# A gated cross-attention and ternary feed-forward kernel: q of five batches and the ternary weights transposed by DMA, weights made ternary by ScalarE, maxima split by TensorE

### Which function is being tuned?

```python
def attention(q, k, v):                        # q: layernorm(x), k = v = ctx_512
    scores = einsum('bkgsd,bktd->bkgst', qh, kh) / sqrt(8)
    weights = softmax(scores, axis=-1)
    return einsum('bkgst,bktd->bkgsd', weights, vh)

def bit_linear(x, w, b):
    gamma_x = clip(max(abs(x), axis=-1), 1e-05, None)
    scale_x = 127.0 / gamma_x
    x_dq = clip(round(x * scale_x), -128.0, 127.0) / scale_x
    gamma_w = clip(mean(abs(w)), 1e-05, None)
    w_dq = clip(round(w / gamma_w), -1.0, 1.0) * gamma_w
    return einsum('bsd,hd->bsh', x_dq, w_dq) + b

x = x + tanh(g_xattn[0]) * attention(layernorm(x), ctx_512, ctx_512)
n = layernorm(x)
hidden = silu(bit_linear(n, gate_w, gate_b)) * bit_linear(n, val_w, val_b)    # 256 -> 1024
x = x + tanh(g_ffn[0]) * bit_linear(hidden, out_w, out_b)                      # 1024 -> 256
```

### What does the change do?

- q of batches 3 to 7 is no longer transposed by TensorE and copied by ScalarE and VectorE: a DMA that transposes, on the queue of SyncE, takes it from `q_nat` to `q_stack` (128x2048 bf16, 512 KB). It is issued in slot k for batch k+2, behind the DMAs of the maxima of batch k-1.
- The rounded weights, which still carry the constant MAGIC, become ternary by ScalarE's Sign with -MAGIC as bias, six passes of 128x1024, in slots 4 to 7. GpSimd's pass to whole numbers is left out. Three DMAs that transpose (512 KB each, on the same queue, in slots 6, 7 and 8) take the place of TensorE's transposes and VectorE's moves out of PSUM.
- The maxima: VectorE only rounds them to bf16; TensorE forms the remainder in PSUM by a matmul of the full maxima with the identity and one of the rounded maxima with the negated identity, and transposes the rounded ones by a third.
- The matmuls on `ones` that only keep TensorE busy change in number: 2, 2, 6 and 2 instead of 2 each behind the four score steps of slot 0, 2 more there, and 2 ahead of the maxima of batches 2 to 6.
- Some small steps of VectorE in slot 7, and one exponential behind it, change places.

```diff
-    Q_AT = (PAIRS - 1, 1)
+    Q_AT, Q_BY_PE = (PAIRS - 1, 1), 3
...
-    WARM = (12, 4, 2)
+    WARM, WARM_FRONT = (12, 4), (2, 2, 6, 2)
     WARM_AT = {(1, 0): 4, (1, 1): 2}
-    WARM_MAX, WARM_MID, WARM_SLOTS = 3, 3, (1, 2)
+    WARM_MAX, WARM_TURN, WARM_MID, WARM_SLOTS = 3, 2, 3, (1, 2)
...
     ROUND_AT = {2: (0,), 3: (1,), 6: (2,)}
-    WHOLE_AT = {2: (0,), 4: (1,), 6: (2,)}
+    SIGN_AT = {(4, 1): (0, 0), (5, 1): (0, 1), (6, 1): (1, 0), (6, 2): (1, 1), (7, 1): (2, 0), (7, 2): (2, 1)}
+    MOVE_AT = {6: 0, 7: 1, 8: 2}
...
+        max_high = sb("max_high", [P, 2, 2 * PG], BF16)
...
+        minus_b = sb("minus_b", [P, P], BF16)
...
-        gvT = sb("gvT", [P, 2, KC, NB, P], BF16)
+        gvT = sb("gvT", [P, 2, NB, KC, P], BF16)
...
-        w_at = {(3, 6): 0, (4, 6): 1, (5, 6): 2, (6, 6): 3, (7, 6): 4, (8, 4): 5}
+        w_at = {}
...
                 fills.append(("s", k, p))
-                if p == Q_AT[k > 0] and k + 1 < B:
+                if p == Q_AT[k > 0] and k + 1 < Q_BY_PE:
                     fills.append(("q", k + 1, 0))
...
+
+        def in_count(b):
+
+            return 16 * len(range(b, Q_BY_PE - 1, -2))
...
                     sp.wait_ge(misc_free, free_after(turn_no[("max", b)] + 1))
-                    for e in range(2):
-                        row = e * HALF_ROWS + STACK
-                        sp.dma_start(q_stack[row:row + MP, b, :],
-                                     max_T[e * MP * PG:(e + 1) * MP * PG, b % 2, :]).then_inc(max_out[b % 2], 16)
+                    for part in range(MP):
+                        row = STACK + part
+                        sp.dma_start(q_stack[row:row + HALF_ROWS + 1:HALF_ROWS, b, :],
+                                     max_T[part * 2 * PG:(part + 1) * 2 * PG, b % 2, :]).then_inc(max_out[b % 2], 16)
+                b = k + 2
+                if Q_BY_PE <= b < B:
+                    sp.wait_ge(q_split, 5 * b)
+                    sp.dma_start(q_stack[:, b, :].rearrange("p (h s) -> p h s", s=S), q_nat[:, b % 2].rearrange("s h c d -> s (h c d)"),
+                                 transpose=True).then_inc(q_in[b % 2], 16)
+                if k in MOVE_AT:
+                    i = MOVE_AT[k]
+                    sp.wait_ge(w_signed, 2 * (i + 1))
+                    dst = outT[:].rearrange("p r (c e) -> p (r c) e", c=KC) if i == 2 else gvT[:, i].rearrange("p r c h -> p (r c) h")
+                    sp.dma_start(dst, w_int[i][:], transpose=True).then_inc(w_done[i], 16)
                 if k == 7:
...
                     pool.wait_ge(q_split, done + 1)
-                    if b >= 2:
+                    if b >= Q_BY_PE + 2:
+                        pool.wait_ge(q_in[b % 2], in_count(b - 2))
+                    elif b >= 2:
                         pool.wait_ge(q_tr, 2 * (b - 1))
...
-
-            def whole_weights(i, half):
...
                         round_weights(i, half)
-                for i in WHOLE_AT.get(k, ()):
-                    for half in range(2):
-                        whole_weights(i, half)
                 if k == 4:
...
                         act.wait_ge(max_out[s], 32 * (n // 2))
-                    last = nc.scalar.activation(max_T[:, s, :], misc_b[0:2 * MP * PG, 0:S], ACT.Copy)
+                    last = nc.scalar.activation(max_T[:, s, :], misc[0:2 * MP * PG, 0:S], ACT.Copy)
                 elif kind == "xq":
...
+
+            def sign_weights(i, half):
+
+                cols = slice(half * RH, (half + 1) * RH)
+                act.wait_ge(w_rounded, 2 * i + half + 1)
+                src, dst = w_sb[i][:, cols], w_int[i][:, cols]
+                if i == 2:
+                    src = src.rearrange("p (h r) -> p r h", r=NB)
+                    dst = w_int[2][:].rearrange("p (r c h) -> p c r h", r=NB, c=KC)[:, half]
+                nc.scalar.activation(dst, src, ACT.Sign, bias=minus_magic[:]).then_inc(w_signed, 1)
...
             act.dma_start(ctx_sb[:], ctx_kv.rearrange("b t c -> t b c")).then_inc(ctx_in, 16)
+            act.wait_ge(const_done, 2)
+            nc.scalar.activation(minus_b[:], ident_b[:], ACT.Copy, scale=-1.0).then_inc(minus_done, 1)
             keys(0)
...
                             exps(*scores_at(k, u))
-                    if p == Q_AT[k > 0] and k + 1 < B:
+                    if p == Q_AT[k > 0] and k + 1 < Q_BY_PE:
                         queries(k + 1)
...
                         sum_weights(*SUM_AT[k, p])
+                    if (k, p) in SIGN_AT:
+                        sign_weights(*SIGN_AT[k, p])
                     if (k, p) == (1, 1):
...
             exps(B - 2, 4)
+            exps(B - 2, 5)
             evacuate(("max", B - 1))
-            exps(B - 2, 5)
             outputs_out(B - 3)
...
                 if p == 0 and b >= 2:
-                    dve.wait_ge(max_step, 2 * (b - 1))
+                    dve.wait_ge(misc_full, turn_no[("max", b - 2)] + 1)
                 at = 2 * (fill_no["s", b, p] % 2)
...
-            def split_max(b, i):
...
-            def move_weights(n):
...
+            def high_max(b):
+
+                dve.wait_ge(a_free, PAIRS * (b + 1))
+                if b >= 2:
+                    dve.wait_ge(misc_full, turn_no[("max", b - 2)] + 1)
+                nc.vector.tensor_reduce(max_high[:, b % 2], neg_max[:, b % 2].unsqueeze(2), AX.X, ALU.max).then_inc(max_step, 1)
...
-                if 1 <= k and k + 1 < B:
+                if 1 <= k and k + 1 < Q_BY_PE:
                     queries(k + 1)
...
                 x_scales(x_b, 6)
-                if x_batch(k - 4) is not None:
-                    stats2_of(x_batch(k - 4), 0)
-                if pair and k:
-                    stats1_of(2 * pair + 1, 0)
-                x_scales(x_b, 7)
-                if x_batch(k - 4) is not None:
-                    stats2_of(x_batch(k - 4), 1)
-                if pair and k:
-                    stats1_of(2 * pair + 1, 1)
-                if turns[k][6] and turns[k][6][0] == "w":
-                    move_weights(turns[k][6][1])
+                if k < B - 1:
+                    if x_batch(k - 4) is not None:
+                        stats2_of(x_batch(k - 4), 0)
+                    if pair and k:
+                        stats1_of(2 * pair + 1, 0)
+                    x_scales(x_b, 7)
+                    if x_batch(k - 4) is not None:
+                        stats2_of(x_batch(k - 4), 1)
+                    if pair and k:
+                        stats1_of(2 * pair + 1, 1)
                 row_max(k, 3)
                 weights_step(k, 3)
-                split_max(k, 0)
-                split_max(k, 1)
+                high_max(k)
                 if k == 0:
...
                 weights_step(k, 4)
+                if k == B - 1:
+                    stats2_of(3, 0)
+                    x_scales(2, 7)
+                    stats2_of(3, 1)
...
             stats2_of(5, 1)
-            move_weights(WUNITS - 1)
             outputs_in(6)
...
                     pe.wait_ge(misc_free, free_after(n))
-                    if order[n - 1][0] == "w":
-                        pe.wait_ge(w_done, order[n - 1][1] + 1)
...
                 elif kind == "max":
-                    if n < 2:
-                        keep_warm(7, WARM_MAX)
-                    pe.wait_ge(max_step, 2 * (n + 1))
-                    last = nc.tensor.transpose(misc_b[0:2 * MP * PG, 0:S], max_parts[:, s].rearrange("s e i g -> s (e i g)"), ident_b[:])
-                elif kind == "w":
...
+                    if n < B - 1:
+                        keep_warm(7, WARM_MAX if n < 2 else WARM_TURN)
+                    if n == 0:
+                        pe.wait_ge(minus_done, 1)
+                    pe.wait_ge(a_free, PAIRS * (n + 1))
+                    nc.tensor.matmul(misc[2 * PG:4 * PG, 0:S], neg_max[:, s], ident[:], start=True, stop=False)
+                    pe.wait_ge(max_step, n + 1)
+                    nc.tensor.matmul(misc[2 * PG:4 * PG, 0:S], max_high[:, s], minus_b[:], start=False, stop=True)
+                    last = nc.tensor.matmul(misc[0:2 * PG, 0:S], max_high[:, s], ident_b[:], start=True, stop=True)
                 elif kind == "xq":
...
                 pe.wait_ge(k_ready, b // 2 + 1)
-                pe.wait_ge((q_low, q_high)[p // 2], b + 1)
+                if b < Q_BY_PE:
+                    pe.wait_ge((q_low, q_high)[p // 2], b + 1)
+                else:
+                    pe.wait_ge(q_in[b % 2], in_count(b))
                 fill_ready(("s", b, p))
...
                     pe.wait_ge(a_free, PAIRS * B)
-                    pe.wait_ge(w_done, 2 * WU)
+                    pe.wait_ge(w_done[0], 16)
+                    pe.wait_ge(w_done[1], 16)
                     pe.wait_ge(b_rows, 96)
...
                 for c in range(KC):
-                    nc.tensor.matmul(ps[:, bank, :], xqT[:, t, c, :], gvT[:, which, c, half * HB:(half + 1) * HB, :],
+                    nc.tensor.matmul(ps[:, bank, :], xqT[:, t, c, :], gvT[:, which, half * HB:(half + 1) * HB, c, :],
```

(23 more changed lines are left out.)

### Where does the old version spend its time?

The page is one execution under the profiler, slowest core; times in us unless marked ns, Lnnn a source line. Parts: engine busy times, 40 slices in busy tenths (PEclk is TensorE's granted clock), DMA queues, the critical chain, the costliest instruction groups (busy, mean ns, idle before and its releaser), DMA issues.

```text
span 132.4 us, 3185 instructions
## 1 busy us (share of the span) xinstructions
PE 115.4 (87%) x1055; PEld 65.7 (50%) x1059; DVE 109.2 (82%) x260; ACT 91.0 (69%) x180; POOL 100.8 (76%) x173
## 2 busy tenths in 40 slices
PE   3988599799989989798996997989999999897881
PEld 3966487575454444453543353342335455453770
DVE  5988995768887869999799987796899897879951
ACT  3056516999889777876974767789599768967310
POOL 7328898989988994999849986788485899599600
PEclk9999959999999999999999679999999999999999
DMA  5669920000000000000000000000000001110112
GB/s 104 144 272 413 389 72 2 2 7 5 0 5 10 0 10 0 1 3 0 10 0 0 7 11 0 5 2 2 0 7 0 0 0 40 40 35 10 65 56 79
DMA packets 5241, 5.99 MB, mean 45 GB/s; under 512 B 2538, under 2 KB 4714, under 8 KB 4970
## 3 DMA queue, kind: packets, MB, share of 16 engines
q1 hardware_dynamic: 4042, 5.41, 11.7%
q10 hardware_dynamic: 1184, 0.39, 1.2%
HBM read 4.60 MB, written 1.05 MB: 43 GB/s over the span
## 4 chain that ended last, share of the span: by engine, by line
PE 42%; DVE 18%; ACT 15%; POOL 9%; issue 8%; DMA 4%; SPq 1%; ACTq 0%; POOLq 0%; DVEq 0%
PE ps L1252 8%; PE ps L1231 7%; DVE neg_max L821 6%; PE ps L1298 5%; ACT probs L590 5%; PE ps L1292 5%; PE ps L1214 4%; PE ps L1258 3%; DMA ctx_sb<-in_ctx 3%; PE ps L1190 2%; ACT q_stack L609 2%; ACT hqT L734 2%; PE ps L1202 2%; PE ps L1238 2%; PE ps L1269 2%
## 5 line engine op out<-in xcount | busy, mean ns | idle before, releaser
L821 DVE TENSOR_REDUCE neg_max<-ps 128x8 f32<-128x1024 f32 x32 | 38.8, 1216 | 7.1 <-PE ps L1202 7.0
L590 ACT ACTIVATE probs<-ps 128x512 f32<-128x512 f32 x64 | 35.7, 603 | 5.0 <-PE ps L1214 4.1
L1214 PE MATMUL ps<-q_stack,k_stack 50*128 50x512 bf16 x64 | 19.7, 392 | 3.0 <-ACT probs L590 1.5
L1298 PE MATMUL ps<-ones 128*128 128x128 f32 x106 | 17.8, 321 | 2.1 <-POOL ident_b L309 2.1
L1231 PE MATMUL ps<-probs,v_tiles 128*32 128x512 f32 x128 | 17.9, 632 | 0.0
L1298 PEld LDWEIGHTS ps<-ones 128*128 128x128 f32 x106 | 15.6, 227 | 3.2 <-POOL ident_b L309 2.1
L1252 PE MATMUL ps<-gvT,xqT 128*128 128x512 bf16 x60 | 16.5, 380 | 0.8 <-ACT gate L597 0.6
L1202 PEld LDWEIGHTS ps<-k_stack,q_stack 48*128 48x128 bf16 x256 | 9.1, 98 | 14.7 <-issue 13.7
L1202 PE MATMUL ps<-k_stack,q_stack 48*128 48x128 bf16 x256 | 14.4, 226 | 2.1 <-DVE neg_max L821 1.3
L917 DVE TENSOR_TENSOR w_sb<-gate,ps 128x512 f32<-128x512 f32 x16 | 10.8, 676 | 3.2 <-ACT gate L597 3.1
L734 ACT ACTIVATE hqT<-ps 128x512 bf16<-128x512 bf16 x15 | 8.2, 593 | 7.3 <-PE ps L1269 7.3
(11 more groups left out here) (129 smaller groups left out, 238.3 us busy)
## 6 DMA issues: line engine op xcount, KB each, us to landing
w_sb<-in_L_ffn_gate_w SPq DMA_DIRECT2D x1, 1024.0 KB, 9.5
w_sb<-in_L_ffn_val_w SPq DMA_DIRECT2D x1, 1024.0 KB, 12.5
w_sb<-in_L_ffn_out_w SPq DMA_DIRECT2D x1, 1024.0 KB, 11.8
out<-y SPq DMA_DIRECT2D x7, 128.0 KB, 1.7
x_sb<-in_x SPq DMA_DIRECT2D x1, 512.0 KB, 10.4
ctx_sb<-in_ctx ACTq DMA_DIRECT2D x1, 256.0 KB, 3.9
x_sb<-in_x SPq DMA_DIRECT2D x2, 128.0 KB, 3.2
x_sb<-in_x SPq DMA_DIRECT2D x1, 256.0 KB, 4.0
```

Source lines behind the costliest of these rows:

```text
L590: nc.scalar.activation(probs[:, n % PRING, :], ps[:, 4 + n % 2, :], ACT.Exp, scale=SCALE).then_inc(exp_done, 1)
L821: nc.vector.tensor_reduce(neg_max[:, b % 2, :].rearrange("s (e pg) -> s e pg", e=2)[:, :, p * G:(p + 1) * G], ps[:, at:at + 2, :].rearrang ...
L1214: nc.tensor.matmul(ps[:, 4 + n % 2, :], k_stack[row:row + ROWS, b, p, :], q_stack[row:row + ROWS, b, p * G * S:(p + 1) * G * S], start=Tru ...
L1298: nc.tensor.matmul(ps[:, bank, 0:P], ones[:], ones[:], start=True, stop=True)
```

### How long did it take before?

| | before |
|---|---|
| time, median of 3 runs | 134.43 us |
| time of the profiled execution | 134.37 us |
| its span | 132.4 us |
| granted TensorE clock, mean of the span | 0.973 of full speed |
| TensorE busy | 115.4 us, 87% |
| VectorE busy | 109.2 us, 82% |
| GpSimd busy | 100.8 us, 76% |
| ScalarE busy | 91.0 us, 69% |
| chain that ended last: TensorE, VectorE, ScalarE, GpSimd | 42%, 18%, 15%, 9% |

### What was predicted before the run?

From about 20 to 80 us TensorE and VectorE were taken to alternate as the bound. Between TensorE's net near 3 us and VectorE's gross of about 11, it took 4 to 5 us of gain: 130.0 us, 126.5 to 134.5.

### Did it help?

The edit cost 2.2% of the run time.

| | before | after |
|---|---|---|
| time, median | 134.07 us (133.36 to 134.57, 4 runs) | 136.68 us (135.78 to 138.57, 4 runs) |
| ratio to before, 95% interval | | 1.0217 [1.0148, 1.0286] |
| span of the profiled execution | 132.4 us | 134.0 us |
| granted TensorE clock, mean | 0.973 | 0.962 |
| TensorE, VectorE, ScalarE, GpSimd busy | 115.4, 109.2, 91.0, 100.8 us | 114.7, 99.4, 94.4, 95.1 us |

The kernel became slower. VectorE did lose 9.8 us of work; ScalarE gained 3.4 us; TensorE lost 0.7 us.

What follows compares the result with a forecast made beforehand.

Steps and rivals of the forecast that it cites:

- the price of the six Sign passes: ScalarE gains six sign passes, about 1.1 us each by the nearest pass over the weights, and has room at 7.36 of 10 us.
- VectorE's 11 us as an upper end: VectorE loses five q copies, six moves of ternary weights and eight subtractions, about 11 us in all.
- 4 to 5 us: Gain taken between TensorE's net and VectorE's gross: about 0.7 us for each of six batches.
- TensorE's net of near 3 us: TensorE loses 8.5 us of transposes, gains 0.4 us per batch for eight batches of maxima and 2 to 3 us of warming.
- TensorE and VectorE take turns: From about 20 to 80 us no single engine sets the pace; TensorE 9.21 of 10 us at 45 to 55, VectorE 9.79 at 65 to 75.
- new matmuls on ones: Additional warming matmuls on TensorE, estimated at some 2 to 3 us, counted within its net.
- The transposes stay hidden: The DMA transposes have most of a batch between issue and first use, so their landing should stay hidden.
- The strongest way to a slower end: Transposes landing at 10.4 us hold up the next maxima some 2 us, five batches, about 138 us; slower in all 0.14.
- could eat part of the gain: A lower granted clock on a less busy TensorE takes part of the gain; no size or own chance given.

### Why was the prediction wrong?

**The main cause.** The two Sign passes over the out weights read every eighth float32 element and take 2.2 us each on ScalarE; the four over the other weights, read straight through, take 1.18 us. Both long ones stand in slot 7 (from the moment at which the maxima of batch 6 leave PSUM to that of batch 7), where ScalarE has no gap left: it was busy for 6.05 of 6.10 us. The exponentials wait behind them, TensorE waits 1.90 us for an exponential, and its granted clock is halved from 77 to 86.5 us. Slot 7 went from 8.9 to 11.1 us, and the rest from 50.8 to 52.0 us, though the kernel before had some 3 us of half clock in its slot 7 as well. With the same passes read straight and nothing else changed, slot 7 took 8.3 us at full clock and the kernel 133.27 us, 0.998 of before, instead of 136.68 us, 1.022 of before. When additional matmuls on ones held the clock and the strided passes stayed, the kernel took 134.92 us and slot 7 still 10.8 us. By the spans (134.0 us, 132.6 with the clock held, 130.0 with straight passes) ScalarE's time is up to 2.6 us of the loss and the clock 1.3 us or more; the added matmuls themselves, 0.86 us in the chain, blur that division.

**The step that failed: the price of the six Sign passes.** The forecast took 1.1 us for each, from the nearest pass over weights, and found room on ScalarE, "barely so in the two batches that hold two passes each". It did not look at how the operands are read. The six took 9.1 us, not 6.6; one of these two batches held 4.4 us instead of 2.2, and room that was barely there was gone. The strided reading was in the diff; nothing had to be measured for it to be suspected. The Trainium skill (Advanced Engine Details and Errata, SBUF Cachelines) says that accesses which all fall on different 16-byte lines are penalised. Here the step is 32 bytes, and the trace agrees with 2.2 against 1.18 us, though no run here tells apart reading and writing, whose order was changed together.

**The second step that failed: VectorE's 11 us as an upper end, with 4 to 5 us taken between it and TensorE's net of near 3 us.** The work went (VectorE 109.2 to 99.4 us), but the lead before slot 7 was only 1.8 us: slots 3 to 6 became 0.2 to 0.9 us shorter each, slot 2 0.85 us longer. The forecast read the pace from busy shares ("TensorE and VectorE take turns"). In the chain that ended last in the kernel before, only about 3.5 us of the removed VectorE work stands, one copy of q, two moves of weights and two steps of subtractions, and from 51.4 to 64 us that chain is GpSimd's, with 2.0 us of the pass to whole numbers (start, us, engine, tile, line):

```profile
53.15 2.02 POOL w_int L472 x2
66.74 0.55 DVE q_stack L801
69.26 0.66 DVE gvT L850
71.30 1.04 DVE max_parts L837
78.57 0.57 DVE outT L850
80.53 0.63 DVE max_parts L837
```

In slots 3 to 5 the chain of the changed kernel runs from an exponential over TensorE's scores and products to ScalarE's copy, to TensorE's transposes and to the maxima; VectorE is hardly in it. And 0.45 us of new matmuls on ones stand in it in each of five slots. The forecast counted those, at 2 to 3 us, as part of TensorE's busy time, where they were to be paid by the transposes that went; all the added ones together took 4.4 us (17.8 to 22.2 us), and the two in each of these slots stand between the attention's output and the maxima, on the path. Measured: without those matmuls, the strided passes left as they were, the span at a clock of 0.961 was 131.9 us, against 133.9 to 134.0 at 0.962 with them. With straight passes the span at full clock was 130.0 us, as before the change (129.8 to 130.0 at 0.998); with straight passes and without those matmuls it was 128.0 us, and the median 130.73 us, 0.971 of before. So at full clock 2 us of gain were in the rest of the change, eaten by those matmuls and then by the strided passes. The median of 130.73 us lies near the forecast of 130.0, but not for the forecast's reason alone: three of those four runs were granted 0.987 to 0.999, the kernel before beside them 0.971 to 0.984. What the transposes by DMA and what the maxima by TensorE bring, each alone, no run shows.

**What held.** The transposes stay hidden: 512 KB land in 4.3 to 6.3 us. The strongest way to a slower end, that they land as late as a 512 KB load (10.4 us) and hold up the maxima, is not what happened: with q of batch 3 given back to TensorE the maxima of batch 1 went out 1.27 us earlier, and the span at equal clock fell by 0.3 us. (The sum of that way was off besides: five times 2 us on a forecast of 130.0 us are 140, not 138.) The time came out slower by another way, of which the forecast had only the clock, as "could eat part of the gain". ScalarE was no worse a place for straight passes than GpSimd: with GpSimd in its place the span at full clock was 130.1 us. Whether straight passes cost ScalarE something stays open, as slots 4 to 7 then took 31.7 us instead of 33.4 and what follows 52.6 instead of 50.9.

### What carries over to other kernels?

Busy time that is taken off an engine is worth at most what of it stood on the path that ended last: here about 3.5 of VectorE's 11 us. An operation that moves to another engine is priced by its shape and by how it reads: a group of equal shape read straight is no price for one read in steps. A slot in which an engine has room "barely" is to be counted out instruction by instruction, because the engine that feeds TensorE costs twice when it is late, by its own time and by the clock. Matmuls that only hold the clock are not free where they stand on the path between two dependent steps; there they cost their full time in every slot.

### What did the runs show of the hardware?

- ScalarE on 128x1024 float32 to bf16: 1.16 to 1.21 us straight, 2.2 us with the elements 32 bytes apart.
- A DMA that transposes 128x2048 bf16 (512 KB) lands 4.3 to 6.3 us after its issue. It holds SyncE for 1.4 to 1.9 us at issue, against 0.5 us for the small plain moves, and what stands behind it on that queue waits: the maxima of batch 1 were out of PSUM at 28.7 us and went out at 29.85 us.
- The granted clock was half (1.2 GHz) from 77 to 86.5 us, right behind the idle stretch of 1.90 us, in the changed kernel; with that idle time filled by matmuls on ones it stayed full (2.4 GHz) through the same stretch. Shorter stretches at half clock stand in other traces: some 3 us from about 74 us on in the kernel before, and from about 34 to 37 us in the changed kernel with straight passes.
- The same kernel is granted different clocks from run to run: the changed kernel with straight passes and without the matmuls on ones ahead of the maxima had spans from 128.0 us at 0.999 to 132.0 us at 0.948.
